# Splitting more edge sums into two f32r products in a graph, mixer and expert layer

## The chip, the cores and the metric

The kernel runs on one core of a Trainium2 chip. The metric is the device time of one launch in microseconds, the median of several runs. The engines are called as in the profile: PE is TensorE (matrix products), PEld its weight loads, DVE is VectorE, ACT is ScalarE, POOL is GpSimd, SP is SyncE, which only issues DMAs here. Each engine runs its own list of instructions in order, and semaphores order the lists against each other.

## The reference

One layer on 3125 nodes of 256 features: a relational graph sum in two directions over 53125 edges, a mixer with linear attention and an MLP, and after both a mixture of eight experts with two per token.

```python
xn = _layernorm(x)
# graph part, both directions (src/dst exchanged for the second)
proj = einsum('ni,rio->rno', xn, W)              # 16 relations
m = (proj[etypes, src_idx] + bias) * norm_per_edge[:, None]
out = segment_sum(m, dst_idx, num_segments=n)    # + 2 * xn @ loop_weight + self_bias
# mixer part
h = linear_no_attn(layernorm(xn), ...) + xn
y = gelu(layernorm(h) @ W1.T + b1) @ W2.T + b2 + h
x = x + graph + y
x = x + experts(_layernorm(x))                   # top 2 of 8
```

## The kernel before

The nodes lie in 25 tiles of 128. The stages follow each other in time, and the engines overlap them.

**Forward table** (0 to about 420 us). For each node tile, PE multiplies the transposed tile by the weights of all 16 relations, 512 columns at a time (`project`, L696): 200 slots of two products. ACT copies each result out of PSUM (L689) and SP stores it as a table of 51200 rows in HBM. Meanwhile DVE, PE and ACT sort the edges of the first direction by target node into tiles of 128.

**Second table with forward sums** (about 420 to 1036). 200 more slots project the second table. In the same slots the edges of the first direction are summed. POOL fetches 128 table rows at a time by an indirect DMA (`gather`, L755), 416 gathers per direction, into a ring of 32 message buffers. A sum (`sum_tile`, 440 per direction) is a product of a 128x128 one-hot matrix, made by DVE (L766), and a 128x257 message buffer, the last column counting. DVE adds each sum to its node tile (`add_sums`, L859). The first 400 forward sums are spread over the slots by `forward_upto`: about 2.2 a slot up to slot 135, where the second direction's edges are being sorted (DVE L520 to L529, PE L603), and 1.83 after.

**Split sums.** An f32 product is two records on PE in the trace. Half of the 400 forward sums, those with odd number, go another way: ACT copies the message into the type f32r (`high_half`, L831), DVE subtracts that from the message and writes the rest in the same type (`low_half`, L839), and PE multiplies both by the one-hots, 258 and 256 columns, into one bank (L790, L791). Six pairs of buffers serve this. ACT runs four sums ahead of the end of the next slot and DVE two. For every four sums each engine loads the places of the messages into registers.

**Mixer** (about 1038 to 1410). 25 turns make keys and queries, with the 40 last forward sums and the first 111 of the second direction between (`rows_upto`: about six sums a turn, two before the product with the loop weight and the rest after). Then come 25 turns of keys and 25 of attention, with more sums of the second direction.

**MLP** (about 1420 to 1738). 13 turns, each of two node tiles: eight steps of the first layer (L1977), each followed by a gelu on ACT (L1752), then eight steps of two products of the second layer (L1986). After each of the 16 steps about one sum of the second direction follows, paced by `mlp_step`. PE may start step j of the first layer when gelu j-2 is done. All these sums are f32 products. In the middle and at the end of a turn DVE finishes node tiles (L1409 to L1429).

**Order of waits around the change.** A gather with number 32 or more in the program waits until every sum that may read its buffer is done: the sum 24 after the first user, so gathers run at most eight sums ahead. Gathers 16 to 31 of either direction wait instead until the sum 16 places before is done, as there are 16 gather semaphores. Up to slot 135 three PSUM banks take the sums, four after; PE may not sum into a bank until DVE has added what it holds.

**Experts** (about 1740 to 2228): routing, gathers of tokens, 56 tiles of expert products.

Of the kernel before, what the change touches and what calls it, by code (L numbers as in the profile page):

```python
# [24 lines left out]
ARENA, OHS = 34780, 8  # L25
HB, XL, XT = 6, 12 * C + 240, 12
# [78 lines left out]
def build(nc, a, out):  # L105
# [12 lines left out]
    with ctx:  # L118
# [23 lines left out]

        arena = sb("arena", ARENA)
# [588 lines left out]
        hi = [half_t[:, j * (C + 2):(j + 1) * (C + 2)] for j in range(HB)]  # L732
        hi_ones = half_t[:, 0:HB * (C + 2)].rearrange("p (j w) -> p j w", w=C + 2)[:, :, C:C + 2]
        lo = [half_t[:, HB * (C + 2) + j * C:HB * (C + 2) + (j + 1) * C] for j in range(HB)]
# [35 lines left out]
        def sum_tile(e, n):  # L770
# [16 lines left out]
            if n in rank:  # L787
                i = rank[n]
                e.wait_ge(s_lo, i + 1)
                pe.matmul(ps[sum_bank(n)][:, 0:C + 2], oh[n % OHS], hi[i % HB], start=True, stop=False)  # L790
                pe.matmul(ps[sum_bank(n)][:, 0:C], oh[n % OHS], lo[i % HB], start=False, stop=True).then_inc(s_sm, 1)  # L791
# [23 lines left out]
        def load_halves(eng, at, n):  # L815

            _, v = nc.values_load_multi_w_load_instructions(
                placei[0][0:1, n:n + 4], engines=(eng.engine,), min_val=0, max_val=(RING - 1) * W,
# [3 lines left out]
        def high_half(e, n):  # L822

            i = rank[n]
            if n % 4 == 1:
                load_halves(act, high_at, n - 1)
            for m in range(n - 1, n + 1):
                e.wait_ge(s_ga[m % GS], 16 * (m // GS + 1))
            if i >= HB:
                e.wait_ge(s_sm, split[i - HB] + 1)  # L830
            act.activation(hi[i % HB][:, 0:C], msg_all[:, ds(high_at.pop(n), C)], ACT.Copy).then_inc(s_hi, 1)  # L831

        def low_half(e, n):

            i = rank[n]
            if n % 4 == 1:
                load_halves(vec, low_at, n - 1)
            e.wait_ge(s_hi, i + 1)
            vec.tensor_tensor(lo[i % HB], msg_all[:, ds(low_at.pop(n), C)], hi[i % HB][:, 0:C],  # L839
                              ALU.subtract).then_inc(s_lo, 1)  # L840
# [49 lines left out]

        def rows_upto(t):
            return TE - LEFT + (M1E - TE + LEFT) * t // NT
# [1228 lines left out]
```

## Time and profile before

| | |
|---|---|
| median of 3 runs | 2233.06 us (2233.02 to 2239.92) |
| profiled execution | 2230.17 us |
| its span in the trace | 2228.4 us |
| mean granted TensorE clock | 0.956 |
| PE busy, share of the span | 89% |
| DVE, ACT, POOL busy | 55%, 30%, 43% |

The span goes from the first to the last instruction of one profiled execution. Busy time is summed over one engine; an engine that is idle names the engine, line or DMA that ended its wait. Where the profile puts "remote" or "another core or an unknown queue", it has found no record that released the wait.

### The profile page before, as it was taken

The page shows a single profiled execution, that of the slowest core. Times are in us where ns is not written, and L with a number is a line of the kernel's source. Part 1 is how long each engine was busy: PE and PEld are TensorE (multiplying, and loading weights), DVE is VectorE, ACT ScalarE, POOL GpSimd, SP SyncE. Part 2 cuts the span into 40 slices and gives each one's busy share as a digit, 9 for nine tenths or more (in the row PEclk, how much of TensorE's full clock was granted, in tenths as well). Part 3 has the DMA queues.
Part 4 walks back from the last instruction along what each step waited for, and adds up shares of the span by engine and source line. Part 5 has one row for each costly group of instructions (what it writes and reads, how often), then busy time and mean ns, then how long its engine had stood idle before and what let it go on. Part 6 is the DMA issues. An engine that isn't in the chain of part 4 may idle for free.

```text
span 2228.4 us, 28553 instructions
## 1 busy us (share of the span) xinstructions
PE 1993.6 (89%) x8235; PEld 1354.3 (61%) x8235; DVE 1217.3 (55%) x2687; ACT 675.0 (30%) x1462; POOL 967.0 (43%) x967
## 2 busy tenths in 40 slices
PE   7999999798898898988887687898999769999998
PEld 3456544355455554544554455677777658888897
DVE  4999960177777775444766555554555841111111
ACT  2333333233333333334222121222222562222233
POOL 0000000356666666665456665666664113333332
PEclk9999999999999999999999788899999679999999
DMA  7432335455555555667344444332332284444473
GB/s 278 158 131 101 130 156 235 154 165 172 172 168 176 170 174 184 189 196 238 115 125 134 131 135 121 90 89 87 90 88 62 112 295 118 120 121 121 122 190 88
DMA packets 135875, 328.74 MB, mean 148 GB/s; under 512 B 24592, under 2 KB 66864, under 8 KB 134448
## 3 DMA queue, kind: packets, MB, share of 16 engines
q1 hardware_dynamic: 81744, 201.34, 24.9%
q0 software_dynamic: 50688, 123.79, 21.6%
q10 hardware_dynamic: 3296, 1.80, 0.3%
q8 instruction: 74, 1.21, 0.2%
q14 instruction: 73, 0.60, 0.1%
HBM read 198.13 MB, written 128.71 MB: 147 GB/s over the span
## 4 chain that ended last, share of the span: by engine, by line
PE 72%; DVE 8%; issue 6%; another core or an unknown queue 6%; ACT 4%; DMA 2%; DVEq 1%; POOL 0%; ACTq 0%; POOLq 0%
PE bank L696 24%; PE bank L794 10%; PE bank L2057 9%; PE bank L2068 9%; PE bank L1986 4%; PE bank L1977 4%; DVE arena L859 2%; PE bank L603 2%; PE bank L1887 1%; PE bank L1915 1%; PE bank L790 1%; PE bank L791 1%; DVE arena L415 1%; PE bank L1954 1%
## 5 line engine op out<-in xcount | busy, mean ns | idle before, releaser
L696 PE MATMUL bank<-arena,work 128*128 128x512 f32 x1600 | 739.9, 599 | 14.2 <-issue 7.9
L859 DVE TENSOR_TENSOR arena<-arena,bank 128x257 f32 x880 | 369.9, 420 | 392.5 <-PE bank L794 191.6
L755 POOL DMA_INDIRECT arena<-table_bwd,arena x416 | 397.4, 955 | 257.9 <-PE bank L794 129.2
L755 POOL DMA_INDIRECT arena<-table_fwd,arena x416 | 407.5, 980 | 231.7 <-issue 95.3
L696 PEld LDWEIGHTS bank<-arena,work 128*128 128x128 f32 x1600 | 292.8, 191 | 291.7 <-issue 275.8
L794 PE MATMUL bank<-arena,onehot 128*128 x1360 | 414.8, 404 | 56.8 <-issue 22.1
L689 ACT ACTIVATE arena<-bank 128x512 f32<-128x512 f32 x400 | 238.8, 597 | 588.2 <-PE bank L696 424.9
L794 PEld LDWEIGHTS bank<-arena,onehot 128*128 128x128 f32 x1360 | 248.7, 199 | 143.9 <-issue 117.0
L1801 ACT ACTIVATE arena<-bank,work 128x256 f32<-128x256 f32 (+1 forms) x280 | 120.6, 431 | 284.2 <-PE bank L2057 275.6
L766 DVE TENSOR_TENSOR onehot<-bank,arena 128x512 fp32r<-128x512 f32 x220 | 150.3, 684 | 97.7 <-PE bank L696 97.7
L2057 PE MATMUL bank<-xn,arena 128*128 128x256 f32 (+1 forms) x1120 | 202.2, 339 | 0.0
L1593 DVE TENSOR_TENSOR xn<-bank,work 128x256 f32<-128x256 f32 x56 | 23.8, 425 | 321.5 <-PE bank L2068 321.5
L2068 PE MATMUL bank<-arena 128*128 x896 | 199.0, 379 | 0.0
L1114 POOL DMA_INDIRECT out<-xn,work x56 | 89.5, 1598 | 250.0 <-DVE xn L199 181.3
L2057 PEld LDWEIGHTS bank<-xn,arena 128*128 128x128 f32 x1120 | 178.4, 192 | 16.7
L2068 PEld LDWEIGHTS bank<-arena 128*128 128x128 f32 x896 | 169.2, 190 | 22.4
L1080 POOL MEMSET arena<- 128x6425 f32 x1 | 5.5, 5454 | 315.5 <-DVE gmap_bwd L200 315.5
L790 PE MATMUL bank<-halves,onehot 128*128 128x258 f32 x200 | 95.6, 478 | 35.9 <-DVE arena L859 14.3
L1977 PE MATMUL bank<-arena 128*128 128x256 f32 (+1 forms) x416 | 108.3, 383 | 16.0 <-ACT arena L1752 10.7
L1986 PE MATMUL bank<-arena 128*128 128x256 f32 x400 | 105.4, 385 | 9.8 <-ACT arena L1752 6.0
L839 DVE TENSOR_TENSOR halves<-arena,halves 128x256 fp32r<-128x256 f32 x200 | 84.2, 423 | 52.6 <-issue 34.1
L831 ACT ACTIVATE halves<-arena 128x256 fp32r x200 | 82.7, 414 | 95.1 <-DMA arena<-table_fwd,arena 63.4
(331 smaller groups left out, 1953.1 us busy)
## 6 DMA issues: line engine op xcount, KB each, us to landing
table_fwd<-arena SPq DMA_DIRECT2D x100, 512.0 KB
table_bwd<-arena SPq DMA_DIRECT2D x100, 512.0 KB
arena<-in_W SPq DMA_DIRECT2D x35, 1024.0 KB
arena<-in_W SPq DMA_DIRECT2D x2, 4096.0 KB, 13.4
arena<-table_fwd,arena POOLq DMA_INDIRECT x416
arena<-table_bwd,arena POOLq DMA_INDIRECT x416
work<-x_transposed SPq DMA_DIRECT2D x50, 128.0 KB
mix_rows<-arena SPq DMA_DIRECT2D x25, 256.0 KB
```

The costliest lines, as they stand in the source:

```text
L689: act.activation(ar(STG0 + s % 8 * 512, 512), ps[4 + s % 2][:, :], ACT.Copy).then_inc(s_po, 1)
L696: last = pe.matmul(ps[4 + s % 2][:, :], xT[t % 2][:, k * P:(k + 1) * P], ar(W_off[d] + k * 4096 + c * 512, 512), start=(k == 0), stop=(k = ...
L755: e.indirect_dma_start(msg[m % RING][:, 0:C], None, table[d], bass.IndirectOffsetOnAxis(ap=idx[d][:, j:j + 1], axis=0)).then_inc(s_ga[m % ...
L766: vec.tensor_tensor(oh_all[:, b:b + 4, :], iota_at[bank].unsqueeze(1).broadcast_to(four), loc[n // TE][:, c:c + 4].unsqueeze(2).broadcast_ ...
L790: pe.matmul(ps[sum_bank(n)][:, 0:C + 2], oh[n % OHS], hi[i % HB], start=True, stop=False)
L794: pe.matmul(ps[sum_bank(n)][:, 0:W], oh[n % OHS].bitcast(f32), msg_all[:, ds(place.pop(n), W)], start=True, stop=True).then_inc(s_sm, 1)
L859: vec.tensor_tensor(to, to, ps[sum_bank(n)][:, 0:W], ALU.add).then_inc(s_ac, 1)
L1801: act.activation(hT7[u % 2][:, j * C:j * C + n], ps[1 + j % 4][:, 0:n], ACT.Gelu, bias=aux[u % AR][:, 4 + j:5 + j]).then_inc(s_c7, 1)
L1977: last = pe.matmul(ps[4 + j % 2][:, 0:n], ar(W1T_off + k * HID + j * P, P), z2T[:, k * C:k * C + n], start=(k == 0), stop=(k == 1))
L1986: pe.matmul(bank, hT[:, j * C + u * P:j * C + (u + 1) * P], ar(W2T_off + j * C, C), start=(j == 0), stop=False)
L2057: last = pe.matmul(ps[1 + j % 4][:, 0:n], w1b[u % 4][:, k * HID + j * P:k * HID + (j + 1) * P], xT7[u % 2][:, k * C:k * C + n], start=(k = ...
L2068: last = pe.matmul(ps[5 + t % 2][:, 0:C], h, arena[:, ds(x * 2048 + (WE2 + j * C), C)], start=(j == 0), stop=(j == 7))
```

## The change

- Three of four forward sums are split, those whose number is no multiple of four, in place of every second: 300 in place of 200 of the first 400.
- Every second sum of the MLP turns that has messages of its own is split too, 98 of 196, with four pairs of buffers (`halves_mlp`) in arena columns that are free by then. ACT makes a high half three sums ahead of PE, after the gelu of the same step; DVE makes a low half two sums ahead, before the add.
- Gathers 16 to 31 of a direction wait for the gather that used their semaphore last and, in the second direction, for the sums that read their buffer.
- Of the 151 sums in the mixer's 25 turns the first eight turns take eight each, and the rest is spread over the other 17.

```diff
+HM, ML = 4, 7312
...
+        def half_buffers(x, n):
+
+            w = C + 2
+            return ([x[:, j * w:(j + 1) * w] for j in range(n)], [x[:, n * w + j * C:n * w + (j + 1) * C] for j in range(n)],
+                    x[:, 0:n * w].rearrange("p (j w) -> p j w", w=w)[:, :, C:w].bitcast(f32))
+        hi, lo, hi_ones = half_buffers(half_t, HB)
+        hi_m, lo_m, hi_m_ones = half_buffers(half_m, HM)
...
+        def parts(n):
+
+            i = rank[n]
+            return (hi[i % HB], lo[i % HB]) if n < TE else (hi_m[i % HM], lo_m[i % HM])
...
             if GS <= j < RING:
-                G.wait(s_sm, d * TE + j - GS + 1)
-            elif m >= RING:
-                G.wait(s_sm, last_step(m - RING) + 1)
+                e.wait_ge(s_ga[m % GS], 16 * (m // GS))
+            if m >= RING:
+                e.wait_ge(s_sm, last_step(m - RING) + 1)
...
         def high_half(e, n):
...
-            if i >= HB:
-                e.wait_ge(s_sm, split[i - HB] + 1)
-            act.activation(hi[i % HB][:, 0:C], msg_all[:, ds(high_at.pop(n), C)], ACT.Copy).then_inc(s_hi, 1)
+            before = sharing(n)
+            if before is not None:
+                e.wait_ge(s_sm, before + 1)
+            act.activation(parts(n)[0][:, 0:C], msg_all[:, ds(high_at.pop(n), C)], ACT.Copy).then_inc(s_hi, 1)
...
+        def split_in(lo, hi):
+
+            return [n for n in range(lo, hi) if n in rank]
...
-        split = [n for n in range(TE - LEFT) if n % 2 == 1]
-        rank = {n: i for i, n in enumerate(split)}
...
+        split = [n for n in range(TE - LEFT) if n % 4]
+        split_m = [n for n in range(M4E, TE + EC) if n % 2 == 1]
+        rank = {n: i for i, n in enumerate(split + split_m)}
+
+        def sharing(n):
+
+            mine, count = (split, HB) if n < TE else (split_m, HM)
+            i = mine.index(n)
+            return mine[i - count] if i >= count else None
+
         def rows_upto(t):
-            return TE - LEFT + (M1E - TE + LEFT) * t // NT
+            return TE - LEFT + 8 * min(t, 8) + (M1E - TE + LEFT - 64) * max(0, t - 8) // (NT - 8)
...
+                def add_with_halves(lo, hi):
+
+                    for n in range(lo, hi):
+                        for m in split_in(n + 2, n + 3):
+                            low_half(e, m)
+                        add_sums(e, n, n + 1)
...
-                    add_sums(e, mlp_upto(i), mid)
+                    add_with_halves(mlp_upto(i), mid)
                     finish(0, range(2 * i, 2 * i + nu))
-                    add_sums(e, mid, mlp_upto(i + 1))
+                    add_with_halves(mid, mlp_upto(i + 1))
...
+                def high_halves(k):
+
+                    for m in split_in(M4E if k == 0 else mlp_step(k) + 3, mlp_step(k + 1) + 3):
+                        high_half(e, m)
...
                         act.activation(hT[:, j * C:j * C + n], ps[4 + j % 2][:, 0:n], ACT.Gelu,
                                        bias=b1col[:, j:j + 1]).then_inc(s_gl, 1)
+                        high_halves(16 * i + j)
                     if i + 1 < TURNS:
                         normalise_pair(i + 1)
+                    for j in range(8, 12):
+                        high_halves(16 * i + j)
+                    if i + 1 < TURNS:
                         z2_out(i + 1)
+                    for j in range(12, 16):
+                        high_halves(16 * i + j)
```

DVE in the slots where the second direction is sorted, before. L520, L525 and L529 are steps of the sort, L817 loads message places, L839 is a low half, L859 an add, L766 makes one-hots:

```order
L525 TENSOR_TENSOR arena<-arena 128x648
L520 TENSOR_TENSOR arena<-arena 128x648
L817 TENSOR_LOAD work
L839 ISA
L839 TENSOR_TENSOR halves<-arena,halves 128x256
L859 ISA
L859 TENSOR_TENSOR arena<-arena,bank 128x257
L766 TENSOR_TENSOR onehot<-bank,arena 128x512
L859 ISA
L859 TENSOR_TENSOR arena<-arena,bank 128x257
L529 TENSOR_TENSOR work<-arena 128x1024
```

The same engine and stretch now, a few slots away (the lines have moved: L856 is the low half, L879 the add, L781 the one-hots, L523 and L532 steps of the sort):

```order
L781 TENSOR_TENSOR onehot<-bank,arena 128x512
L532 TENSOR_TENSOR work<-arena 128x1024
L202 TENSOR_SCALAR arena<-arena,small 81x440 x2
L523 TENSOR_TENSOR arena<-arena 128x648
L856 ISA
L856 TENSOR_TENSOR halves<-arena,halves 128x256
L856 ISA
L856 TENSOR_TENSOR halves<-arena,halves 128x256
L879 ISA
L879 TENSOR_TENSOR arena<-arena,bank 128x257
```

Two low halves now stand in a row behind the sort steps and ahead of the slot's adds, where one stood before.

DVE in an MLP turn, before (L845 loads the columns that the sums are added to):

```order
L859 TENSOR_TENSOR arena<-arena,bank 128x257
L845 TENSOR_LOAD gmap_bwd
L859 ISA
L859 TENSOR_TENSOR arena<-arena,bank 128x257
L859 ISA
L859 TENSOR_TENSOR arena<-arena,bank 128x257
L766 TENSOR_TENSOR onehot<-bank,arena 128x512
L859 ISA
L859 TENSOR_TENSOR arena<-arena,bank 128x257
```

And now (L833 loads message places, L865 columns):

```order
L879 TENSOR_TENSOR arena<-arena,bank 128x257
L865 TENSOR_LOAD gmap_bwd
L879 ISA
L879 TENSOR_TENSOR arena<-arena,bank 128x257
L833 TENSOR_LOAD gmap_bwd
L856 ISA
L856 TENSOR_TENSOR halves_mlp<-arena,halves_mlp 128x256
L879 ISA
L879 TENSOR_TENSOR arena<-arena,bank 128x257
L781 TENSOR_TENSOR onehot<-bank,arena 128x512
L879 ISA
L879 TENSOR_TENSOR arena<-arena,bank 128x257
```

A load and a low half have come between the adds; every other low half comes without a load.

ACT in the MLP turns, before: eight gelus (L1752), two normalisations (L1731) and two copies of transposes (L1740) per turn:

```order
L1740 ACTIVATE arena<-bank,small 128x256 x2
L1752 ACTIVATE arena<-bank,small 128x256 x8
L1731 ACTIVATE Pm<-xn,small 128x256 x2
L1740 ACTIVATE arena<-bank,small 128x256 x2
L1752 ACTIVATE arena<-bank,small 128x256 x8
```

And now, inside the gelus of one turn (L1793 the gelu, L848 the high half):

```order
L1793 ACTIVATE arena<-bank,small 128x256 x2
L833 TENSOR_LOAD gmap_bwd
L848 ISA
L848 ACTIVATE halves_mlp<-arena 128x256
L1793 ACTIVATE arena<-bank,small 128x256 x2
L848 ISA
L848 ACTIVATE halves_mlp<-arena 128x256
L1793 ACTIVATE arena<-bank,small 128x256 x2
```

After every second gelu there is now a high half, half of them with a register load ahead.

## Rows read from the trace of the kernel before

**Rows 1.** The page, part 4: chain that ended last, shares by engine.

```profile
PE 72%; DVE 8%; issue 6%; another core or an unknown queue 6%; ACT 4%; DMA 2%; DVEq 1%; POOL 0%; ACTq 0%; POOLq 0%
```

**Rows 2.** Windows: us, busy PE, PEld, DVE, ACT, POOL, PE clock, DMA share, GB/s.

```profile
432.00:860.00 428.00, 375.60 (x1509) 214.52 (x1509) 303.16 (x710) 132.38 (x294) 273.16 (x278) 0.98 0.54 168
860.00:1036.00 176.00, 160.36 (x503) 86.30 (x502) 90.32 (x218) 58.77 (x124) 114.82 (x120) 0.99 0.61 193
...
1420.00:1738.00 318.00, 290.50 (x1327) 241.62 (x1325) 161.37 (x354) 72.71 (x153) 182.06 (x192) 0.98 0.28 80
```

**Rows 3.** Timeline, PE: start, duration, line, operation, count; split and f32 sum.

```profile
707.23 0.68 PE L790 MATMUL bank<-halves,onehot 128*128 128x258 f32 x1
...
707.75 0.28 PE L791 MATMUL bank<-halves,onehot 128*128 128x256 f32 x1
...
707.87 0.59 PE L794 MATMUL bank<-arena,onehot 128*128 x2
```

**Rows 4.** Timeline, DVE and ACT in the sort slots; in brackets idle time and releaser.

```profile
701.72 0.43 DVE L839 TENSOR_TENSOR halves<-arena,halves 128x256 fp32r<-128x256 f32 x1 [0.53 <-DVE arena L520]
...
711.38 0.42 ACT L831 ACTIVATE halves<-arena 128x256 fp32r x1 [0.51 <-issue]
...
778.86 0.42 DVE L839 TENSOR_TENSOR halves<-arena,halves 128x256 fp32r<-128x256 f32 x1
779.20 0.42 DVE L859 TENSOR_TENSOR arena<-arena,bank 128x257 f32 x1
779.83 0.42 DVE L859 TENSOR_TENSOR arena<-arena,bank 128x257 f32 x1 [0.21 <-issue]
```

**Rows 5.** Waits of DVE, 432 to 860: us in total, times, longest.

```profile
DVE arena L859 <- remote: 29.5, 15, 13.2
DVE arena L859 <- PE bank L791: 20.3, 16, 2.8
DVE arena L859 <- PE bank L794: 20.2, 18, 2.4
```

**Rows 6.** Waits of PE, 432 to 860.

```profile
PE bank L794 <- DVE onehot L766: 8.5, 11, 1.3
PE bank L790 <- DVE halves L839: 8.5, 8, 2.5
```

**Rows 7.** Timeline, PE: products of two slots after the sort.

```profile
946.33 1.88 PE L696 MATMUL bank<-arena,work 128*128 128x512 f32 x4
948.73 1.88 PE L696 MATMUL bank<-arena,work 128*128 128x512 f32 x4
```

**Rows 8.** Timeline, POOL: a gather that nothing holds back.

```profile
775.82 0.95 POOL L755 DMA_INDIRECT arena<-table_fwd,arena  x1 [0.30 <-issue]
```

**Rows 9.** Timeline, SP, DVE and ACT in the mixer turn 3.

```profile
1053.16 0.33 SPq L1192 DMA_DIRECT2D mix_rows<-arena  x1
...
1064.69 0.42 DVE L1317 SCALAR_TENSOR_TENSOR X<-bank,X 128x256 f32<-128x256 f32 x1
...
1070.71 0.60 ACT L1695 ACTIVATE arena<-bank 128x512 f32<-128x512 f32 x1 [10.17 <-remote]
```

**Rows 10.** Timeline, PE: products of two neighbouring steps in the MLP.

```profile
1600.91 1.03 PE L1977 MATMUL bank<-arena 128*128 128x256 f32 x4
...
1602.21 1.03 PE L1977 MATMUL bank<-arena 128*128 128x256 f32 x4
```

**Rows 11.** Waits of DVE in the MLP turns, 1420 to 1738.

```profile
DVE arena L859 <- PE bank L794: 109.4, 102, 3.4
DVE arena L859 <- remote: 23.6, 9, 3.7
```

**Rows 12.** Waits over the whole span: high halves for gathers.

```profile
ACT halves L831 <- DMA arena<-table_fwd,arena: 63.4, 47, 2.6
```

**Rows 13.** Windows of the gathers alone (L755): POOL busy, PE clock, DMA share, GB/s.

```profile
860.00:1036.00 176.00, 114.82 (x120) 0.99 0.61 193
...
1420.00:1738.00 318.00, 182.06 (x192) 0.98 0.28 80
```

More of the change, by code:

```diff
@@ L141, in end_of_block @@
             nc.all_engine_barrier()
+        with nc.sbuf_tensor("arena_lead", [P, ML], f32), nc.sbuf_tensor("halves_mlp", [P, HM * (2 * C + 2)], f32r) as half_m:
+            pass
         arena = sb("arena", ARENA)
@@ L731, in build @@
         oh = [onehot[:, j * P:(j + 1) * P] for j in range(OHS)]
-        hi = [half_t[:, j * (C + 2):(j + 1) * (C + 2)] for j in range(HB)]
-        hi_ones = half_t[:, 0:HB * (C + 2)].rearrange("p (j w) -> p j w", w=C + 2)[:, :, C:C + 2]
-        lo = [half_t[:, HB * (C + 2) + j * C:HB * (C + 2) + (j + 1) * C] for j in range(HB)]
+        def half_buffers(x, n):
[4 more added lines that the diff above has]
+        hi_m, lo_m, hi_m_ones = half_buffers(half_m, HM)
+        assert IDXF <= ML and ML + HM * (2 * C + 2) <= STG0
+        def parts(n):
+            i = rank[n]
+            return (hi[i % HB], lo[i % HB]) if n < TE else (hi_m[i % HM], lo_m[i % HM])
         msg_all = ar(R2, RING * W)
@@ L787, in sum_tile @@
             if n in rank:
[L788 to L791, printed above, removed]
+                high, low = parts(n)
+                e.wait_ge(s_lo, rank[n] + 1)
+                pe.matmul(ps[sum_bank(n)][:, 0:C + 2], oh[n % OHS], high, start=True, stop=False)
+                pe.matmul(ps[sum_bank(n)][:, 0:C], oh[n % OHS], low, start=False, stop=True).then_inc(s_sm, 1)
                 place.pop(n)
@@ L1082, in _ @@
                 nc.gpsimd.memset(msg_ones, 1.0).then_inc(s_ones, 1)
-                nc.gpsimd.memset(hi_ones.bitcast(f32), 1.0).then_inc(s_ones, 1)
+                nc.gpsimd.memset(hi_ones, 1.0).then_inc(s_ones, 1)
                 e.wait_ge(s_post, 1)
@@ L1305, in _ @@
                             V.link(vec.memset(zk[j][:, C:W], 1.0))
-                    for n in range(halves_upto(s - 1, 2), halves_upto(s, 2)):
-                        if n in rank:
-                            low_half(e, n)
+                    for n in split_in(halves_upto(s - 1, 2), halves_upto(s, 2)):
+                        low_half(e, n)
                     add_sums(e, forward_upto(s), forward_upto(s + 1))
@@ L1415, in finish @@
                     V.join()
+                def add_with_halves(lo, hi):
[3 more added lines that the diff above has]
+                        add_sums(e, n, n + 1)
+                for n in split_in(M4E, M4E + 2):
+                    low_half(e, n)
                 e.wait_ge(s_bi, 32)
@@ L1651, in _ @@
                     late_sort_copies(s)
-                    for n in range(halves_upto(s - 1, 4), halves_upto(s, 4)):
-                        if n in rank:
-                            high_half(e, n)
+                    for n in split_in(halves_upto(s - 1, 4), halves_upto(s, 4)):
+                        high_half(e, n)
                 def z_row(n):
```

15 lines of the change are left out of this document (8 added, 7 removed).

## The prediction

> **What bounds the kernel now.** I read the chain of work that ended last first: PE (the matrix engine) holds 72% of it, DVE 8%, ACT 4% [rows 1]. So the end moves where PE's own work shrinks or where PE waits less. Then the stretches, since the change touches four of them: the slots with the second sort (432 to 860 us, "sort slots"), the slots behind it (860 to 1036, "late slots"), the mixer turns (1042 to 1244) and the MLP turns (1420 to 1738). PE is busy for 376 of 428 us, 160 of 176 and 291 of 318 in the three that the splits touch [rows 2]. DVE is busy for 303 of 428 us in the sort slots, the highest load of any other engine; in the late slots and the MLP it is near half. Last I read what each engine waits for there, for the cost of a split falls on DVE and ACT.
>
> **The price of a split on PE.** An f32 sum is two matmul records, a split sum one of 258 and one of 256 columns. By the ends of three neighbours [rows 3]: the 258-column one ends at 707.23 + 0.68 = 707.91, the 256-column one at 708.03, the f32 sum behind them at 708.46. So a half takes 0.12, a split about 0.24, an f32 sum 0.43, and a split saves PE 0.19 us where PE is never short of work.
>
> **Its price on DVE and ACT.** One low half on DVE: at 778.86 it starts and the next operation starts at 779.20, so 0.34 (its own 0.42 overlaps) [rows 4]. Two adds in a row are 0.63 apart, since the second waits for the first; an operation between them hides that. A register load ahead of a low half shows as 0.53 of idle DVE, ahead of a high half as 0.51 of idle ACT, whose high half takes 0.42. In the forward pass the loads exist already, one per four sums; in the MLP the change adds 49 on either engine.
>
> **Sort slots: 0 (-14 to +25).** The planner puts 286 of the 400 forward sums there, 114 behind. A further quarter is split: 72 and 28. PE saves 72 x 0.19 = 13.7 us. DVE gets 72 x 0.34 = 24.5 more. Its waits for PE there are 29.5 ("remote", where all wait for PE) + 20.3 + 20.2 = 70, of which 13.2 is one pause at the start; so 57 us can take it up [rows 5]. But only three PSUM banks serve these sums: PE may not sum into a bank until DVE has added what is in it, and DVE does its sort steps and low halves ahead of the adds. PE already waits 8.5 us there for one-hots and 8.5 for low halves [rows 6]. If those waits grow as DVE's spare time falls, 17 x 57/(57 - 24.5) = 30, that is 13 more, and they eat PE's gain. The ends: all of PE's gain kept, or all of DVE's addition on the path. I take 0.
>
> **Late slots: -5 (-5.3 to +2).** No sort, DVE half idle. Two undisturbed slots start 2.40 apart [rows 7]. PE's part falls by 28 x 0.19 = 5.3. The next in line is POOL: a gather takes 0.95 with 0.30 ahead of it, 1.25 [rows 8], and 1.83 sums a slot make 2.28, just under the 2.40 - 0.09 = 2.31 that PE then needs. So nearly all of it counts; +2 if the gathers stretch.
>
> **First gathers of a direction: 0.** Gathers 16 to 31 no longer wait for the first sums but for the gather before on their semaphore and for their buffer. That fills 32 buffers ahead instead of 16. Behind that each gather is held to eight sums ahead, as before. It costs nothing and buys nothing by itself; it makes the next part possible, since eight sums a turn ask POOL for 8 x 1.25 = 10 us a turn.
>
> **Mixer turns: -3 (-4 to +3).** The number of sums is the same, 151; turns 0 to 7 get eight, the later ones about five. Where DVE is the bound that only moves work. But in turn 3 ACT's copy waits 10.17 us until 1070.71, while DVE's last operation began at 1064.69 [rows 9]. ACT's copy there must wait for the mixer row of turn 0 to be stored, which SP issued at 1053.16 behind the loads of x and of the MLP weights; I take that landing to be the end of the wait. Six more sums ahead of it cost DVE 6 x 0.63 = 3.8 us, which lie in that wait, and come off the later turns. -3, as part may just push it; +3 if turns 5 to 7 run out of gathers.
>
> **MLP turns: -12 (-19 to +26).** 98 sums are split. Now a step, two 256-column f32 products and a sum, lasts 1602.21 - 1600.91 = 1.30 [rows 10], PE without a gap; every second one falls to 1.11. PE saves 98 x 0.19 = 18.6. DVE gets 98 x 0.34 + 49 x 0.53 = 59 us, against 109.4 + 23.6 = 133 of waits for PE [rows 11]: it goes from 58% to some 80% taken. ACT gets 98 x 0.42 + 49 x 0.51 = 66 us, at 73 of 318 busy now [rows 2]. The gathers need 196 x 1.25 = 245 us of a stage that would last some 300. All three fit, none by much: I leave 6 us for PE's new waits (in the sort slots, with DVE at 87%, they are 17 of 428, or 4%; at 80% half that share of 300). New on ACT: a high half stands between two gelus, and waits for its gather there; PE's product two steps on needs that gelu. In the forward pass such waits are 63.4 us in 47 [rows 12]. The upper end is priced as a rival.
>
> **Sum.** 0 - 5 + 0 - 3 - 12 = -20 against the profiled execution's 2230.2: 2210. That execution lies 2.9 under the median of the three runs; I add 2 here and below, so **2212**. What a measurement of this kernel can tell from no change is about 0.3%, 6.7 us: 2226 to 2240 is "same".
>
> **Rivals.**
> All gains kept, DVE and ACT costing nothing: -13.7 - 5.3 - 3.8 - 18.6 = -41, 2191. For it: DVE's 57 and 133 us of waits are more than it gets. Against: three banks and an in-order queue. 0.10.
>
> DVE takes over the sort slots: +24.5, with -5, -3 and -12 elsewhere: +4.5, 2237, no change. For it: 303 busy, the 17 us of waits, sort steps in bursts. 0.13.
>
> Gelu waits for gathers, the slower side: in the MLP a high half sits on ACT until its gather has landed, three sums ahead of PE, while a gather is at most eight sums ahead. One wait costs 63.4/47 = 1.35 us [rows 12]. One in three of the 98: 33 x 1.35 = 45, less 18.6, is +26 in the MLP and +18 in all: 2250. From 20 such waits on the path the kernel gains nothing (27 - 18.6 - 5 - 3 = 0). Against: POOL has 1.25 a gather and PE about 1.25 a step, so a gather three sums on was issued some five steps before. 0.12.
>
> Gathers slow down under the low halves. A gather takes 114.82/120 = 957 ns in the late slots, where 60 low halves run, and 182.06/192 = 948 in the MLP, where none do [rows 13]: hardly any effect. If instead each new low half held POOL for its 0.42, the MLP's gathers would need 245 + 98 x 0.42 = 286 of 300 us, the gain there halves to -6, the late slots lose theirs, and the sum is 0 + 0 - 3 - 6 = -9: 2223. 0.07. The Trainium skill has a rule of this kind: "SBUF — State Buffer", section "Who interferes with whom", says that a vector instruction with two SBUF inputs contends with a GpSimd instruction that reads SBUF, and that the loser waits for the whole instruction; the low half has two such inputs. By that rule the time is this rival's; the trace, with 9 ns, speaks for the forecast.
>
> The split saves nothing, as its second weight load shows on PE: 2230 less the mixer's 3, 2229. Against: rows 3. 0.05.
>
> **How the numbers follow.** Forecast 0.53 (2196 to 2226), the others as given. Faster: 0.51 + 0.10 + 0.05 = 0.66; slower: 0.12 and a little of the sort-slot rival, 0.13; same 0.21. The range runs from the first rival to the edge of "same", 2190 to 2240, and leaves out the gelu rival and the low tail, under 0.2.
>
> **What the new profile would show.** f32 sums fall from 680 to 482 and split ones rise from 200 to 398. Sort slots: PE's waits for one-hots and low halves up from 17 to about 30, slot length the same; far more means the second rival. Late slots: undisturbed slots 2.31 apart. Mixer: the wait in turn 3 falls from 10 to about 6. MLP: steps alternating 1.30 and 1.11, DVE's waits for PE down to some 60, gelus still released by PE; if they are released by a gather's DMA through the high halves, the slower rival holds. I am wrong if the MLP stretch doesn't shorten by 6 at least, or if the sort slots move by over 14 either way.

## The result, and the profile after

The changed kernel takes 2258.25 us in the median of nine runs (2252.62 to 2265.82), the kernel before, measured beside it, 2236.54. The ratio is 1.0098, 95% interval 1.0083 to 1.0113: slower by 1%, about 22 us. The forecast was 2212, faster. The two traces exaggerate the loss: the changed kernel's profiled execution took 2267.1 us, above all nine, and the kernel before's 2230.2, below all ten, so the traces lie 37 us apart where the medians lie 22 apart.

The page of the changed kernel, busy time by engine, and the chain that ended last:

```profile
PE 1978.1 (87%) x8235; PEld 1341.5 (59%) x8235; DVE 1282.7 (57%) x2886; ACT 741.5 (33%) x1660; POOL 979.3 (43%) x967
...
PE 70%; DVE 11%; issue 8%; another core or an unknown queue 4%; ACT 3%; DMA 2%; DVEq 1%; POOL 1%; ACTq 0%; POOLq 0%
```

PE does less work (1978.1 us, 1993.6 before), but what it saved is not missing from the end. Of the chain [rows 1] DVE has taken a larger part, 11% against 8%; "issue" and "another core or an unknown queue", the two shares without a named cause, are 12% together as before. Where the loss arises is read from the first and last records of the lines that bound the stages, in us from the start of the span (slots counted from 1):

| | before | after | later by |
|---|---|---|---|
| copy of slot 4 of the second table (ACT) | 422.2 | 423.1 | 0.9 |
| copy of slot 10 | 452.1 | 470.4 | 18.2 |
| copy of slot 136, end of the sort slots | 864.7 | 890.7 | 26.0 |
| last copy, end of the slots | 1036.6 | 1064.6 | 28.0 |
| first gelu, start of the MLP | 1419.5 | 1454.7 | 35.2 |
| last product of the second layer | 1735.5 | 1770.9 | 35.4 |

So of these traces' loss 17 us arise within six slots, 8 in the other sort slots, 2 in the late slots, 7 in the mixer, and the MLP has neither lost nor gained. The windows of the changed kernel, as long as those of [rows 2] and shifted with the stages (columns as there):

```profile
460.00:888.00 428.00, 369.62 (x1513) 212.19 (x1514) 325.17 (x778) 155.10 (x363) 260.65 (x259) 0.96 0.52 163
888.00:1064.00 176.00, 155.28 (x490) 82.37 (x488) 97.55 (x242) 65.74 (x149) 114.81 (x119) 0.97 0.60 190
1455.00:1773.00 318.00, 281.80 (x1329) 233.94 (x1327) 194.39 (x452) 107.47 (x251) 186.03 (x189) 0.96 0.27 79
```

In the MLP PE is busy 8.7 us less than before, in a stretch of the same length, and the granted clock is 0.96 instead of 0.98.

**The stop at the start.** Some lines of the changed kernel's timeline, the last sum ahead of the stop and what ends it (the releaser in brackets), with two of POOL's gathers (L770) beside it; L879 is the add, L692 the copy of a slot, L805 a split sum:

```profile
432.24 0.59 PE L809 MATMUL bank<-arena,onehot 128*128 x2
...
446.91 0.95 POOL L770 DMA_INDIRECT arena<-table_fwd,arena  x1 [0.30 <-issue]
447.99 0.42 DVE L879 TENSOR_TENSOR arena<-arena,bank 128x257 f32 x1 [15.65 <-remote]
448.52 0.55 PE L805 MATMUL bank<-halves,onehot 128*128 128x258 f32 x1 [15.68 <-issue]
...
454.20 0.55 PE L805 MATMUL bank<-halves,onehot 128*128 128x258 f32 x1 [1.38 <-DVE halves L856]
...
459.63 0.95 POOL L770 DMA_INDIRECT arena<-table_fwd,arena  x1 [0.30 <-issue]
461.30 0.60 ACT L692 ACTIVATE arena<-bank 128x512 f32<-128x512 f32 x1 [26.28 <-remote]
465.62 0.42 DVE L879 TENSOR_TENSOR arena<-arena,bank 128x257 f32 x1 [11.23 <-remote]
466.15 0.55 PE L805 MATMUL bank<-halves,onehot 128*128 128x258 f32 x1 [11.18 <-issue]
```

PE stands still twice, 15.7 and 11.2 us. POOL alone goes on, a gather every 1.25 us, until its 32nd at 459.63. What DVE and ACT wait for in the stop are results of PE: an add follows its sum, a copy its product. Yet the sums and products that they need have records that ended long before, so the profile finds no releaser and says "remote". Adds follow the sums in order: the add at 447.99 is that of the third sum, whose record ended 17.5 us earlier, and the add at 465.62 that of the sum of 432.24, 33 us behind its end. PE in turn may not sum into a bank until the add has emptied it, so it stands still too. Some results come while the gathers go on (447.99), the rest up to 5 us after the last gather's end.

In the kernel before there was one such stop here, the 13.2 us in [rows 5]. L755 is its gather, L859 its add, L790 its split sum:

```profile
440.82 0.95 POOL L755 DMA_INDIRECT arena<-table_fwd,arena  x1 [0.30 <-issue]
444.90 0.42 DVE L859 TENSOR_TENSOR arena<-arena,bank 128x257 f32 x1 [13.21 <-remote]
445.03 0.94 POOL L755 DMA_INDIRECT arena<-table_fwd,arena  x1 [3.26 <-remote]
...
445.43 0.55 PE L790 MATMUL bank<-halves,onehot 128*128 128x258 f32 x1 [13.34 <-DVE arena L859]
```

The gather at 440.82 is the 18th in a row, each 1.25 to 1.66 us after the one before; the 19th has to wait for a sum, and 3 us after the row's end everything is let go.

**A stop in the MLP.** Some lines of the changed kernel's timeline around 1513 us; L2024 is the first layer, L2033 the second, L1793 a gelu:

```profile
1511.02 0.59 PE L809 MATMUL bank<-arena,onehot 128*128 x2
1512.14 1.14 PE L2024 MATMUL bank<-arena 128*128 128x256 f32 x4 [0.54 <-issue]
1513.23 0.28 PE L806 MATMUL bank<-halves_mlp,onehot 128*128 128x256 f32 x1
1515.19 0.47 ACT L1793 ACTIVATE arena<-bank,small 128x256 f32<-128x256 f32 x1 [3.10 <-remote]
1515.34 0.42 DVE L879 TENSOR_TENSOR arena<-arena,bank 128x257 f32 x1 [2.47 <-remote]
1515.47 0.96 POOL L770 DMA_INDIRECT arena<-table_bwd,arena  x1 [1.76 <-remote]
1516.54 2.08 PE L2033 MATMUL bank<-arena 128*128 128x256 f32 x4 [3.03 <-ACT arena L1793]
```

The same picture on a smaller scale: ACT, DVE and POOL are let go within 0.3 us of each other, nothing names by what, and PE loses 3.0 us. Behind it the clock is lower. Windows of 2 us, PE busy first, the granted clock third from the end:

```profile
1511.00:1513.00 2.00, 1.47 (x8) 0.96 (x6) 0.42 (x1) 0.47 (x1) 1.39 (x3) 1.00 0.31 92
1513.00:1515.00 2.00, 0.52 (x4) 0.28 (x2) 0.00 (x0) 0.00 (x0) 0.70 (x1) 1.00 0.47 135
1515.00:1517.00 2.00, 0.46 (x1) 0.46 (x2) 1.15 (x4) 1.76 (x5) 1.23 (x2) 0.64 0.03 4
1517.00:1519.00 2.00, 2.00 (x6) 1.55 (x6) 1.97 (x6) 1.09 (x3) 0.68 (x1) 0.50 0.47 131
1519.00:1521.00 2.00, 2.00 (x7) 1.55 (x6) 1.09 (x3) 0.00 (x0) 0.94 (x1) 0.50 0.00 0
1521.00:1523.00 2.00, 2.00 (x9) 1.74 (x8) 0.42 (x1) 0.00 (x0) 0.95 (x1) 0.65 0.26 70
1523.00:1525.00 2.00, 2.00 (x14) 1.77 (x13) 1.13 (x3) 0.00 (x0) 1.07 (x2) 1.00 0.23 66
```

From 1517 on PE is busy without a gap, first at 0.50, the 1.2 GHz level, and starts six to nine products in 2 us where it starts fourteen at full clock (1523 to 1525). This wait thus costs PE its 3 us and, behind it, some us at half speed. Over the MLP the time at the lower level comes to at most 13.2 us of full-speed time lost (one minus the granted clock, summed over 2 us windows, those in which PE stands included), in seven places; before it was 6.8 us in three.

How late PE's results are seen can be read from all adds for which DVE stood waiting more than 0.3 us. In the MLP before, 38 of 103 such adds start over 1 us after their sum's record has ended, up to 5.1 us; in the changed kernel 40 of 72.

### The profile page after: what moved, and what is told of

The parts are those of the page before. It is cut to its first block, busy times and chain, and to the rows that moved or that the text cites. A ratio compares the mean times of both kernels' runs of the same rounds, so it can differ in the third digit from the quotient of the medians.

```text
span 2265.4 us, 29583 instructions
## 1 busy us (share of the span) xinstructions
PE 1978.1 (87%) x8235; PEld 1341.5 (59%) x8235; DVE 1282.7 (57%) x2886; ACT 741.5 (33%) x1660; POOL 979.3 (43%) x967
## 4 chain that ended last, share of the span: by engine, by line
PE 70%; DVE 11%; issue 8%; another core or an unknown queue 4%; ACT 3%; DMA 2%; DVEq 1%; POOL 1%; ACTq 0%; POOLq 0%
PE bank L699 23%; PE bank L2104 9%; PE bank L2115 8%; PE bank L809 7%; PE bank L2033 4%; PE bank L2024 4%; DVE arena L879 3%; PE bank L805 2%; PE bank L806 2%; PE bank L606 2%; PE bank L1934 1%; DVE halves L856 1%; DVE arena L418 1%; PE bank L2001 1%
## 5 line engine op out<-in xcount | busy, mean ns | idle before, releaser
L699 PE MATMUL bank<-arena,work 128*128 128x512 f32 x1600 | 751.1, 607 | 15.2 <-issue 7.5
L879 DVE TENSOR_TENSOR arena<-arena,bank 128x257 f32 x880 | 369.4, 420 | 343.5 <-remote 99.7
L770 POOL DMA_INDIRECT arena<-table_fwd,arena x416 | 413.7, 995 | 250.6 <-issue 98.5
L770 POOL DMA_INDIRECT arena<-table_bwd,arena x416 | 403.3, 969 | 261.2 <-PE bank L809 99.1
L692 ACT ACTIVATE arena<-bank 128x512 f32<-128x512 f32 x400 | 239.3, 598 | 579.8 <-PE bank L699 458.3
L809 PE MATMUL bank<-arena,onehot 128*128 x964 | 292.5, 408 | 51.2 <-issue 22.8
L809 PEld LDWEIGHTS bank<-arena,onehot 128*128 128x128 f32 x964 | 177.4, 201 | 110.3 <-issue 90.9
L805 PE MATMUL bank<-halves,onehot 128*128 128x258 f32 x300 | 133.1, 452 | 85.0 <-issue 40.9
L781 DVE TENSOR_TENSOR onehot<-bank,arena 128x512 fp32r<-128x512 f32 x220 | 150.4, 684 | 98.2 <-PE bank L699 98.2
L848 ACT ACTIVATE halves<-arena 128x256 fp32r x300 | 117.8, 413 | 98.8 <-DMA arena<-table_fwd,arena 54.6
L856 DVE TENSOR_TENSOR halves<-arena,halves 128x256 fp32r<-128x256 f32 x300 | 118.4, 423 | 54.9 <-issue 27.1
L805 PEld LDWEIGHTS bank<-halves,onehot 128*128 128x128 f32 x300 | 57.9, 193 | 130.3 <-issue 128.1
L2024 PE MATMUL bank<-arena 128*128 128x256 f32 (+1 forms) x416 | 110.8, 390 | 19.0 <-issue 13.1
```

The source lines that it names most:

```text
L692: act.activation(ar(STG0 + s % 8 * 512, 512), ps[4 + s % 2][:, :], ACT.Copy).then_inc(s_po, 1)
L699: last = pe.matmul(ps[4 + s % 2][:, :], xT[t % 2][:, k * P:(k + 1) * P], ar(W_off[d] + k * 4096 + c * 512, 512), start=(k == 0), stop=(k = ...
L770: e.indirect_dma_start(msg[m % RING][:, 0:C], None, table[d], bass.IndirectOffsetOnAxis(ap=idx[d][:, j:j + 1], axis=0)).then_inc(s_ga[m % ...
L781: vec.tensor_tensor(oh_all[:, b:b + 4, :], iota_at[bank].unsqueeze(1).broadcast_to(four), loc[n // TE][:, c:c + 4].unsqueeze(2).broadcast_ ...
L805: pe.matmul(ps[sum_bank(n)][:, 0:C + 2], oh[n % OHS], high, start=True, stop=False)
L809: pe.matmul(ps[sum_bank(n)][:, 0:W], oh[n % OHS].bitcast(f32), msg_all[:, ds(place.pop(n), W)], start=True, stop=True).then_inc(s_sm, 1)
```

## The experiments

Theory: the first gathers, let go at once, make the stop at the start; and the MLP's splits save time on PE that the work around the gathers then takes back. Rivals: the further low halves on DVE make the stops; the halves' own cost eats the gain in the MLP. Each ratio is against the kernel before on the same chip, whose median was 2212, 2232, 2211 and 2211 us in the four series (runs 1 to 4, 5 to 8, 9 to 12, 13 to 16 as they follow here by number).

**Runs 1 to 3, the first gathers.** Run 1, the changed kernel with the old wait in the first direction:

```diff
-            if GS <= j < RING:
+            if d == 0 and GS <= j < RING:
+                G.wait(s_sm, j - GS + 1)
+            elif GS <= j < RING:
                 e.wait_ge(s_ga[m % GS], 16 * (m // GS))
```

> The changed kernel, but gathers 16 to 31 of the first direction wait for the sum 16 places before, as in the kernel before; the rest of the change stays. Burst theory: the pause at the start of the second table's slots (PE idle 15.7 + 11.2 us between 432 and 466 in the changed kernel, 13.3 us between 432 and 445 before) is made by the gathers that are let go at once, so the pause falls back to about 13 us and the time falls by 17, from 2258 to 2241. Low-half theory: the extra low halves on DVE make the pause longer, so it stays near 27 us and the time at 2258. The prediction on record gave this part 0.

Run 2, the kernel before with the new wait in the first direction:

```diff
-            if GS <= j < RING:
+            if d == 0 and GS <= j < RING:
+                e.wait_ge(s_ga[m % GS], 16 * (m // GS))
+            elif GS <= j < RING:
                 G.wait(s_sm, d * TE + j - GS + 1)
```

> The kernel before, and only gathers 16 to 31 of the first direction wait for the gather that used their semaphore last, as in the changed kernel. Burst theory: the pause at the start grows from 13.3 to about 27 to 30 us and the time from 2236 to 2253, with no further low half in the program. Low-half theory: the pause stays at 13 us and the time at 2236.

Run 3, the kernel before, held to eight:

```diff
-            if GS <= j < RING:
+            if d == 0 and GS // 2 <= j < RING:
+                G.wait(s_sm, j - GS // 2 + 1)
+            elif GS <= j < RING:
                 G.wait(s_sm, d * TE + j - GS + 1)
```

> The kernel before, and gathers 8 to 31 of the first direction wait for the sum eight places before them, so eight instead of sixteen are let go at once. Burst theory: the pause scales with the gathers that are let go, 13.3 us at 16 and 27 at 32, so it falls to about 3 to 7 us and the time by 6 to 10, to 2226 to 2230. If the pause has another cause (the load of the next tile of transposed x, or the stores of table rows) it stays at 13 us and the time at 2236.

Measured: run 1 1.0067 (1.0044 to 1.0091), run 2 1.0067 (1.0043 to 1.0091), run 3 0.9958 (0.9941 to 0.9975). Run 2's timeline has both stops, without one low half more than before:

```profile
443.87 0.55 PE L792 MATMUL bank<-halves,onehot 128*128 128x258 f32 x1 [10.26 <-issue]
...
462.12 0.55 PE L792 MATMUL bank<-halves,onehot 128*128 128x258 f32 x1 [13.44 <-issue]
```

Run 3's longest wait of PE between 425 and 470 us:

```profile
PE bank L792 <- issue: 1.9, 1, 1.9
```

So the stop goes with the number of gathers let go: none at eight (runs 3, 7, 12 and 14 to 16), 9 to 13 us at sixteen (runs 1, 4, 5, 6, 8, 9 and 10 and the kernel before), 24 to 27 at thirty-two (runs 2 and 13 and the changed kernel). Low halves are out as its cause. Alone the new wait costs 15 us (0.0067 x 2212); taken back in the changed kernel it gives back only 0.0031, 7 us (1 to 13 by the intervals), so part of the loss there seems to come again from elsewhere; from where no run shows.

**Runs 5 and 6, the other parts alone.** Run 5:

```diff
-        split = [n for n in range(TE - LEFT) if n % 2 == 1]
+        split = [n for n in range(TE - LEFT) if n % 4]
```

> The kernel before, and only the forward splits raised from every second to three of four. The prediction on record: sort slots 0, late slots -5 us, so 0.998 of the time before. Rival, DVE takes over: the 72 further low halves of the sort slots cost up to 24.5 us and the late slots gain nothing, ratio up to 1.011. From the changed kernel, whose slots 10 to 136 took some 7 us longer than before and whose later slots took about the same, I now expect +5 to +8 us, ratio 1.002 to 1.004.

Run 6, the kernel before with the second direction's first gathers free and eight sums a turn:

```diff
+            if d == 0 and GS <= j < RING:
+                G.wait(s_sm, j - GS + 1)
+            elif GS <= j < RING:
+                e.wait_ge(s_ga[m % GS], 16 * (m // GS))
...
-            return TE - LEFT + (M1E - TE + LEFT) * t // NT
+            return TE - LEFT + 8 * min(t, 8) + (M1E - TE + LEFT - 64) * max(0, t - 8) // (NT - 8)
```

> The kernel before, and only the second direction's first gathers set free and eight sums in each of the first eight mixer turns. The prediction on record: -3 us, ratio 0.9987. Rival: POOL cannot feed eight sums a turn (PE waits in turns 4 to 7 for gathers, the mixer was 7 us longer in the changed kernel's trace), +3 to +7 us, ratio 1.0015 to 1.003.

Measured: 1.0012 (0.9999 to 1.0026) and 1.0006 (0.9991 to 1.0020), +3 and +1 us; neither gains and neither explains the loss.

**Runs 4, 8, 9 and 10, the MLP splits.** Run 4 is the changed kernel with the other three parts put back (the forward split, the waits of the gathers and `rows_upto` as before), so only the 98 MLP splits are left.

> The kernel before, and only the MLP's 98 split sums added. By the prediction on record the MLP shortens by 12 us: 2224. By the trace of the changed kernel, where the MLP lasts 318 us as before although PE is busy 9 us less, the split is paid back in waits: 2236, no change. A rival in between: the loss in the changed kernel's MLP came with other parts of the change (the gathers' lead into the MLP), then 2224 to 2230.

Run 8 is run 4 without the halves:

```diff
-                e.wait_ge(s_lo, rank[n] + 1)
+                if n < TE:
+                    e.wait_ge(s_lo, rank[n] + 1)
...
-                        for m in split_in(n + 2, n + 3):
-                            low_half(e, m)
...
-                    for m in split_in(M4E if k == 0 else mlp_step(k) + 3, mlp_step(k + 1) + 3):
-                        high_half(e, m)
+                    pass
```

> The kernel before with the MLP's 98 sums as two f32r products on PE, but without making the halves: the high and low halves of these sums are left out on ACT and DVE, and PE multiplies constant buffers, so this part of the result is left out. It still waits for every gather. If PE bounds the MLP, the whole saving of 18.6 us shows: ratio 0.9917 against the kernel before, and what the full split measured (1.002) is the price of the halves. If the gathers or the waits between POOL and PE bound it, it stays between 0.998 and 1.000, whatever ACT and DVE do.

Run 9 is the kernel before, run 10 is run 8, both with

```diff
             d, j = divmod(m, EC)
+            if d == 1 and j >= 228:
+                return
...
-            if j < EC:
+            if j < EC and not (d == 1 and j >= 228):
```

> The kernel before without the last 188 gathers of the second direction, nearly all that fall into the MLP turns; their sums run as before on what lies in the message buffers, so these messages are left out of the result. It is the base for the next run. If the stops of PE in the MLP (20 to 26 us idle, and 1.2 GHz behind each) come from the gathers beside it, they go: 10 to 20 us less, ratio 0.991 to 0.996. If they don't, 0.999 to 1.001.

> The same 188 gathers left out, and 98 MLP sums as two f32r products of constant buffers, as in the run of the split on PE alone; halves and messages are left out of the result. With the gathers the saving on PE came out at 4 us of 18.6. If the gathers and PE's waits for them take the rest, it comes back here: 15 to 19 us below the run without gathers, 0.0067 to 0.0085 in the ratio. If PE's own stream or the gelus bound the steps, the difference stays near 4 us, 0.002.

Measured: run 4 1.0021 (1.0006 to 1.0037), run 8 0.9982 (0.9969 to 0.9995), run 9 0.9893 (0.9863 to 0.9922), run 10 0.9805 (0.9772 to 0.9837). By medians run 10 is 2189.3 - 2170.7 = 18.6 us below run 9: without the gathers PE's saving, 98 x 0.19 in the prediction, shows whole as far as the intervals tell, 0.003 either way on each, so the agreement to the tenth is luck. With them, run 8, 4 us of it are left, and the halves' work then costs 0.0039 or 9 us more (run 4). Windows of the MLP from the first gelu to the last product (columns as in [rows 2]): run 3, whose MLP is that of the kernel before, on the same chip as run 4:

```profile
1393.20:1701.20 308.00, 287.57 (x1324) 239.40 (x1325) 160.52 (x351) 73.55 (x154) 183.38 (x192) 0.99 0.29 83
```

Run 4, split with halves:

```profile
1405.00:1719.50 314.50, 275.38 (x1323) 229.29 (x1323) 192.69 (x448) 107.31 (x251) 187.42 (x192) 0.98 0.28 81
```

Run 8, split on PE alone:

```profile
1417.20:1734.60 317.40, 277.68 (x1324) 234.58 (x1325) 162.69 (x355) 73.70 (x154) 183.07 (x192) 0.95 0.28 81
```

Run 10, split on PE alone and no gathers:

```profile
1412.00:1680.60 268.60, 262.72 (x1323) 226.79 (x1324) 162.29 (x355) 74.23 (x154) 3.44 (x4) 0.99 0.01 3
```

Length less PE's busy time is PE's idle time: 20.4 us in run 3, 39.1 in run 4, 39.7 in run 8, 5.9 in run 10; run 9, not split and without gathers, has 6.8. Run 3's is a low one: over all traces with gathers it is 20 to 26 us in the ten MLPs that aren't split and 35 to 41 in the six that are. So with gathers a faster PE stands still for some 15 us more, and in run 8's profile the clock of 0.95 makes its work longer too. Without gathers it hardly stands still at all.

What PE stands still for is not a gather's landing: no such wait of PE is listed in these MLPs. Its largest named waits are for gelus, and gelus wait "remote", for products whose records have ended. The waits in the windows above, run 3's (L1754 the gelu, L1988 the second layer) and then run 8's (L1789, L2029):

```profile
ACT arena L1754 <- remote: 14.8, 8, 4.3
PE bank L1988 <- ACT arena L1754: 4.5, 3, 2.8
...
ACT arena L1789 <- remote: 30.9, 15, 5.3
PE bank L2029 <- ACT arena L1789: 13.6, 8, 4.4
```

So the MLP loses by late results too, and the gathers make them late: of the adds for which DVE waited, 46 of 110 start over 1 us after their sum's end in run 8, but 2 of 127 in run 9 and 1 of 118 in run 10.

**Runs 11 and 13, the pace.** Both are run 2 with a memset on POOL behind each of the first 32 gathers, of 384 columns in run 11 and of 32 in run 13:

```diff
+            if d == 0 and j < RING:
+                if j:
+                    e.wait_ge(s_pause, j)
+                nc.gpsimd.memset(pause[:, :], 0.0).then_inc(s_pause, 1)
```

> The kernel before with the first direction's gathers 16 to 31 set free (ratio 1.0067, stops of 10.3 and 13.4 us at the start), and after each of the first 32 gathers a memset of 384 columns on POOL, for which the one behind the next gather waits: gathers then start some 1.7 us apart in place of 1.25. If the stops come from the number of gathers let go, they stay or grow with the longer row, ratio 1.005 to 1.008. If they come from gathers without a break on POOL, they go or fall below 5 us, ratio 0.995 to 0.999.

> As the run with spaced gathers (first direction's gathers 16 to 31 set free, a memset behind each of the first 32), but the memset has 32 columns, about 0.15 us, so gathers start some 1.3 us apart, nearly as close as without it (1.25). If a break of any length lets PE's results through, the stops stay away: ratio 0.995 to 0.999. If the pace does it, they come back, 20 us or more at the start: 1.004 to 1.008.

Measured: run 11 0.9984 (0.9963 to 1.0005), run 13 1.0089 (1.0072 to 1.0107). POOL in run 11:

```profile
438.06 0.95 POOL L759 DMA_INDIRECT arena<-table_fwd,arena  x1 [0.16 <-issue]
439.01 0.44 POOL L764 MEMSET pause<- 128x384 f32 x1
439.61 0.95 POOL L759 DMA_INDIRECT arena<-table_fwd,arena  x1 [0.16 <-issue]
```

and in run 13, with PE's two stops:

```profile
436.68 0.95 POOL L759 DMA_INDIRECT arena<-table_fwd,arena  x1 [0.17 <-issue]
437.62 0.14 POOL L764 MEMSET pause<- 128x32 f32 x1
437.93 0.95 POOL L759 DMA_INDIRECT arena<-table_fwd,arena  x1 [0.17 <-issue]
...
446.18 0.55 PE L798 MATMUL bank<-halves,onehot 128*128 128x258 f32 x1 [14.53 <-issue]
...
464.41 0.55 PE L798 MATMUL bank<-halves,onehot 128*128 128x258 f32 x1 [11.93 <-DVE arena L867]
```

The short memset fits into the 0.30 that stood between the gathers anyway: 1.25 us from gather to gather, as without it, and the stops are there. With 1.55 they are gone (PE's longest wait of that stretch is 1.0), although as many gathers are free. So it is long rows of gathers 1.25 us apart, and a break that leaves this pace as it was does nothing.

**Runs 7, 12 and 14, versions.** Run 7 is the kernel before with eight in both directions; run 12 holds the whole second direction to six; run 14 is run 7 with the 32-column memset behind every gather.

```diff
-            if GS <= j < RING:
-                G.wait(s_sm, d * TE + j - GS + 1)
+            if GS // 2 <= j < RING:
+                G.wait(s_sm, d * TE + j - GS // 2 + 1)
```

> The kernel before, and gathers 8 to 31 of both directions wait for the sum eight places before. For the first direction alone this gave a ratio of 0.9958. If a burst of gathers disturbs the start of the second direction as it does the first, this one is lower by a further 0.002 or more (0.994 or less). If the pause belongs to the first direction alone (stores and loads of the second table beside it), it stays at 0.996; if the mixer needs the lead of sixteen, it rises above 0.997.

```diff
+            if d == 1 and j >= 6:
+                G.wait(s_sm, TE + j - 6 + 1)
+                if m - RING >= 0:
+                    G.wait(s_sm, last_step(m - RING) + 1)
+            elif GS // 2 <= j < RING:
```

> The kernel before with the first direction's gathers 8 to 31 held to eight sums ahead, and all of the second direction held to six ahead from the start. With eight in both directions the ratio was 0.9942. If PE's stops in the mixer and the MLP come from rows of seven to nine gathers without a break, the rows end at six and the stops shrink: 0.992 or less. If the stops come from a lead too small for the gathers to land in time, they grow: 0.996 or more.

> The kernel before with both directions' first gathers held to eight sums ahead (ratio 0.9942), and a memset of 32 columns on POOL behind every gather of the program. If the stops of 2 to 4 us in the mixer and the MLP come from gathers in a row as those at the start do, and a break ends them, PE's idle time in the MLP falls from 25 us to some 10 and the ratio to 0.985 to 0.990. If the pace matters or these stops are of another kind, it stays at 0.993 to 0.996.

Measured: run 7 0.9942 (0.9925 to 0.9959), the fastest whole version and 13 us under the kernel before; run 12 0.9960 (0.9941 to 0.9978); run 14 0.9987 (0.9974 to 1.0000). Run 7 against run 3 (0.9958) is within the intervals, so eight in the second direction is not shown to gain. Six gives nothing over it; but it hardly shortened the MLP's rows (most of the long ones have five or six gathers in either run, the longest eight in run 7 and seven in run 12), so it doesn't tell what shorter rows would do there. Run 14 came out slower than either of its expectations; its memset leaves the pace as it was (see run 13), so it says nothing on what a slower pace would do to the MLP's stops.

**Runs 15 and 16, the changed kernel with run 7's hold,** without and with the short memset behind every gather.

> The changed kernel with gathers 8 to 31 of both directions held to eight sums ahead. If the parts add up, it is 0.9942 plus 0.0012 (three of four) plus 0.0006 (eight sums) plus 0.0021 (MLP splits): 0.998 of the kernel before, where the changed kernel is at 1.0098. If the further splits gain once the burst at the start is gone, 0.990 or less.

> The same with a memset of 32 columns on POOL behind every gather. If breaks end the stops, the saving on PE (18.6 us in the MLP, 19 in the slots by the prediction's terms) shows here: 0.975 to 0.985. If not, it stays with the run without breaks, 0.996 to 1.000.

Measured: 1.0020 (1.0001 to 1.0039) and 1.0039 (1.0016 to 1.0063). The hold takes 0.008 off the changed kernel's 1.0098; the rest of the change costs a further 0.8% against run 7 instead of gaining, more than the 0.4% that runs 4, 5 and 6 add up to. So neither 0.998 nor a gain came about, and why the parts cost more together is open.

## Why the prediction was wrong, step by step

The first step that failed is **"First gathers of a direction: 0 ... It costs nothing and buys nothing by itself"**. It costs 15 us (run 2). The prediction had seen the pause of 13.2 us in [rows 5], in which "all wait for PE", set it aside as a thing that stays, and asked only what the gathers fill. What would have led on are the rows of POOL beside it, shown above: in that pause gathers are issued without a gap, and all engines are let go together once they end. Nor did this term have a range: a cost was not in it.

The second is **MLP turns: -12 (-19 to +26)**: measured +5 (run 4), inside the range but on the other side of nothing. The price on PE was right: by the changed kernel's timeline a step with an f32 sum is 1.30 and one with a split sum 1.11, as forecast:

```profile
1507.74 1.03 PE L2024 MATMUL bank<-arena 128*128 128x256 f32 x4
...
1509.04 1.03 PE L2024 MATMUL bank<-arena 128*128 128x256 f32 x4
...
1510.15 1.03 PE L2024 MATMUL bank<-arena 128*128 128x256 f32 x4
```

What failed is the sentence "I leave 6 us for PE's new waits". The gathers cost the kernel before 24 us (run 9, 0.0107), and with the faster PE 39 (0.9982 - 0.9805, runs 8 and 10): of 18.6 us saved, 4 come through (run 8), and the halves take 9 (run 4). That POOL's 245 us fit into 300 was true and no proof: PE waits for no gather's landing there, but its results are seen late beside the gathers. The lower clock behind such stops was not in the sum at all.

**Late slots, -5, and sort slots, 0:** +3 together (run 5), inside their ranges. PE's waits for low halves and one-hots were forecast to rise from 17 to about 30 us; from 432 to 860 they are

```profile
PE bank L805 <- DVE halves L856: 24.3, 16, 3.1
PE bank L805 <- DVE onehot L781: 7.4, 7, 1.8
```

31.7 against the 17 of [rows 6]. In the late slots some twenty neighbouring slots stand 2.15 to 2.20 apart and some fifteen 2.38 to 2.40 as in [rows 7], between which the forecast's mean of 2.31 lies. PE's busy time there fell by 5.1 us, as forecast (5.3); yet its idle time rose by as much, 15.6 to 20.7 us, at a clock of 0.97 against 0.99, and the stage is no shorter.

**Mixer, -3:** +1 (run 6), inside its range. ACT's wait in turn 3, 10.17 in [rows 9], was to fall to 6. With this part alone it doesn't (run 6), and another of 9.9 follows in turn 4:

```profile
1081.96 0.60 ACT L1697 ACTIVATE arena<-bank 128x512 f32<-128x512 f32 x1 [11.41 <-PE bank L1891]
```

So the wait that was to take up the added sums didn't shrink; this step failed too, if by little.

The parts measured alone add up to 15 + 3 + 1 + 5 = 24 us, and the change cost 22. In runs 1 and 15 they don't add up as well: without the free gathers the change still costs 15 us in run 1, not 9. So that the sum comes so near is in part luck, and 15 us for the gathers and 9 for the rest is a division by single parts, open by some 6 us.

Of the rivals, **gelu waits for gathers** gave the nearest time, 2250, by a cause that isn't there: in the changed kernel's MLP the high halves wait for a gather's DMA twice, 3.9 us in all, where the rival asked for 45, and PE's waits for gelus are 13.5 us, 16.7 before. **Gathers slow down under the low halves**: 976 ns each in run 4 (187.42/192), 955 in run 3 on the same chip (183.38/192) and 953 in run 8 (183.07/192), which makes no halves. So the halves do it, but it is 21 ns for each of 192 gathers, 4 us in all, where 0.42 us for each of 98 low halves would be 41. The Trainium skill ("SBUF — State Buffer", "Who interferes with whom") calls the port pair that VectorE and GpSimd share an exclusive lock, which a vector instruction in a 2-port mode holds for its whole length; the prediction took that for an instruction with two inputs, and the trace doesn't bear it out.

## What to carry to other kernels

A wait that paces transfers may protect the engines beside it: before taking one away, look at what the stretch with the fewest holds already shows, and try a tighter hold as well (run 7 was the best version). Where several engines wait for nothing that the profile names and are let go together, find the engine whose results they share, and what ran beside it. Where an engine saves time in a loop with a second engine, time the saving with the second engine's work left out and with it in; the difference is what the loop takes back. And price a wait on PE with the lower clock behind it.

## What the runs showed of the hardware

While gathers of 128 rows were issued 1.25 us apart, eighteen or more in a row, every engine that used PE's results stood still, 9 to 27 us in all; with 1.55 us between them (run 11) or the row cut at ten (run 3) PE's longest wait there was 1.0 and 1.9 us. Why isn't settled. In those stops PE's records end up to 33 us before DVE's adds see the sums (15.9 in the kernel before, 4.5 in run 3). The Trainium skill, "Perfetto Trace Analysis", section "Tensor Engine Instruction (MATMUL, LD_WEIGHTS)", says that the end of a TensorE record is an estimate and that the semaphore goes out only after PSUM has acknowledged the writes; that leaves room for these rows, but no run here tells a late product from a late semaphore, nor whether the stops are there without the profiler, whose span and clock every run on record has.

The 2 to 5 us stops in the MLP look like the same thing in short: the results are late in the same way, and hardly ever without gathers (runs 9 and 10). Rows there seldom have more than six gathers (a row: each starts less than 1.45 us after the one before), yet in eight traces taken together, of both kernels and of runs 3, 4, 7, 8, 12 and 14, the lateness goes with the place in the row: an add for which DVE waited starts 0.15 us after its sum's end in the median where the sum ends beside one of a row's first three gathers, 0.8 beside the fourth, 1.8 beside the fifth and 2.4 beside the sixth. That is an order in time and no experiment, as a late sum also holds back the next gather; a slower pace was not tried there.
